# An adaLN block on eight cores: the FFN gate moved from the weights to the result, and the last modulation section summed and turned to columns earlier

## The chip, the cores and the metric

The kernel runs on all 8 cores of one Trainium2 chip, every core with its own 128 of the 1024 token rows (2 batches of 512) and no exchange between cores. The metric is the device time of the slowest core in microseconds (us). PE is TensorE, DVE is VectorE, ACT is ScalarE, POOL is GpSimd; SP issues all DMAs.

## The reference

One transformer block with modulation. The modulation vector of a batch is cut into six sections of 512: shift, scale and gate for the attention, shift, scale and gate for the FFN.

```python
mod = (_silu(c) @ wmod).reshape(2, 6, 1, -1)
sa, ca, ga, sb, cb, gb = mod[:, 0], ..., mod[:, 5]
ga = (2 * (ga >= 0) - 1) * jnp.maximum(jnp.abs(ga), 0.25)   # gb in the same way
h = _layernorm(x) * (1 + ca) + sa
x = x + ga * attention(h)        # 32 heads, low-rank q and kv, rotary part, 4096 x 512 output weight
h = _layernorm(x) * (1 + cb) + sb
x = x + gb * (h @ W.T + bias + lora(h))   # W 512 x 512; lora is two products through a width of 128
```

`gb` has one value for each output column, so the gate can be multiplied into the columns of `W`, of the bias and of the second LoRA matrix, or into the result.

## The kernel before, in words

Each engine's program is an order written out by hand; semaphores tie them together. All data is float32; products of the attention are made of high and low parts (`f32r`), so a logical product is three matmuls (hi·lo, lo·hi, hi·hi).

**Slots.** The 32 heads are 32 slots, in 8 groups of 4. In slot i PE forms the scores of head i (L465), turns the probabilities of head i-3 (`turn_probs`, L487), and in the slots of a group also makes the next group's queries, weighs the latents with the probabilities (`weigh_latents`, L498), makes the values of an earlier group (`values`, L513) and projects head i-10 (`project`, L526). DVE takes the row maxima, the low parts `pt_lo` and `v_lo`, the rotary part; ACT takes the exponentials and the high parts `pt_hi`, `v_hi`, `wo_hi`; POOL normalises probabilities (L1204) and forms the low part of the output weights (`wo_lo`, L1196).

**Modulation.** A section's sum over the 512 inputs is four chunks on DVE (`sum_chunk`, L663 to L668), each 128x512, put into slots by `SUMMED_IN` (L50); the sum over the 128 partitions is left to PE, by a product with a column of ones. For a shift or a scale that is `mod_columns` (L340), four products of one column each; for a gate `mod_rows` (L347). The gate of the FFN is finished in three DVE steps, put into slots by `GATE_STEPS` (L46).

**After the last slot.** PE turns heads 29, 30 and 31, projects heads 22 and 23 between them, makes the values of group 6, weighs the latents of group 7 and projects the rest. The last four heads go into two halves of the score banks (`project_last_group`, L542). Then come the columns of the FFN's scale and shift, `mod_columns` twice (L617 to L618), and five dummy products, `keep_warm` (L392). DVE adds the gated attention to x (L902 to L914), takes mean and variance, normalises (L922); PE turns the rows (L624); DVE and ACT scale and shift them (L927, L1137); PE does LoRA's first product (L631), the FFN product and LoRA's second one in three column pieces of 256, 128 and 128 (L638, L642). DVE adds each piece to x2 (L936), SP stores it.

**The gate before.** POOL multiplies bias and the four chunks of the FFN weight by the gate (L1222, L1225) and adds the gated bias to x2 (L1227). DVE multiplies LoRA's second matrix by it (L932). PE's first FFN piece waits for each weight chunk (L637).

Of the kernel before, what the change touches and what calls it, by code (L numbers as in the profile page):

```python
# [14 lines left out]
HC = H // P  # L15
# [27 lines left out]

GATE_A_AT, GATE_B_AT = 6, 19

GATE_STEPS = (7, 10, 14), (20, 22, 27)  # L46

SUM_AT = {GATE_A: 0, SHIFT_B: 1, GATE_B: 2, SCALE_B: 0}

SUMMED_IN = {GATE_A: (-2, -1, 0, 0), SHIFT_B: (10, 11, 11, 12), GATE_B: (15, 15, 18, 18), SCALE_B: (23, 26, 30, 31)}  # L50


def build(nc, x, c_col, w_lat, g_lat_q, g_lat_k, wq_pack, rope_pack, wv_pack, wo_pack, w_mod,
# [8 lines left out]
    with ctx:  # L62
# [3 lines left out]
        def sem(name):  # L66
            return ctx.enter_context(nc.semaphore(name))
# [129 lines left out]
                             "o_done"))  # L197
        chunk_summed = sem("chunk_summed")
        mod2_ready = sem("mod2_ready")
        o_half, w_ffn_gated = sem("o_half"), sem("w_ffn_gated")  # L200
        wo_lo_dve, gate_size = sem("wo_lo_dve"), sem("gate_size")
        pv_half, mod_summed, mod_used, extra_copied, gate_abs, gate_ready, lora_b_ready = (
            sem(n) for n in ("pv_half", "mod_summed", "mod_used", "extra_copied", "gate_abs", "gate_ready",
# [132 lines left out]
        def _(pe):  # L336
# [189 lines left out]
            def project(m):  # L526

                g, h = divmod(m, GH)
                if h == 0:
                    pe.wait_ge(v_hi_ready, g + 1)  # L530
                    pe.wait_ge(v_lo_ready, g + 1)
                if m == 0:

                    pe.wait_ge(extra_copied, 1)
                pe.wait_ge(*wo_split_by(m))
                cols, r = slice(h * P, (h + 1) * P), m % WO_RING
                hi, lo = values_of(g)
                mm(o_bank[:, :], lo[:, cols], wo_hi[:, r, :], start=(m == 0), stop=False)  # L538
                mm(o_bank[:, :], hi[:, cols], wo_lo[:, r, :], start=False, stop=False)  # L539
                mm(o_bank[:, :], hi[:, cols], wo_hi[:, r, :], start=False, stop=(m == NH - GH - 1)).then_inc(o_done, 1)  # L540
# [61 lines left out]
            project(first_left)  # L602
            turn_probs(NH - 2)
            project(first_left + 1)
            turn_probs(NH - 1)
            values(G - 2)
            weigh_latents(G - 1, pt_hi)
            weigh_latents(G - 1, pt_lo)
            project(first_left + 2)
# [2 lines left out]
                project(m)  # L612
            project_last_group()

            pe.wait_ge(v_lo_ready, G)
            pe.wait_ge(mod_summed, 6)
            mod_columns(v_bank, 0, SUM_AT[SCALE_B])  # L617
            mod_columns(v_bank, HC, SUM_AT[SHIFT_B]).then_inc(mod_used, 1)  # L618
            keep_warm(KEEP_WARM_LATE, q_bank)


# [11 lines left out]
            for k, cols in enumerate(PIECES):  # L633
                bank = ffn_bank(k)
                for c in range(HC):
                    if k == 0:
                        pe.wait_ge(w_ffn_gated, c + 1)  # L637
                    mm(bank, h2[:, c, :], w_ffn_sb[:, c, cols], start=(c == 0), stop=False)  # L638
                if k == 0:
                    pe.wait_ge(lora_ready, 1)  # L640
                    pe.wait_ge(lora_b_ready, 2)
                mm(bank, lora_h[:, :], lora_b_sb[:, cols], start=False, stop=True).then_inc(ffn_done, 1)  # L642

        @block.vector
        def _(dve):
# [282 lines left out]
                                mod_col[:, 3, c:c + 1], ALU.mult, ALU.add).then_inc(h2_dve, 1)  # L928

            dve.wait_ge(gate_ready, 2)  # L930
            dve.wait_ge(lora_b_ready, 1)
            v.tensor_tensor(lora_b_sb[:, :], lora_b_sb[:, :], gates[:, 1, :], ALU.mult).then_inc(lora_b_ready, 1)  # L932
            dve.wait_ge(xb_ready, 1)
            for k, cols in enumerate(PIECES):
                dve.wait_ge(ffn_done, k + 1)
                v.tensor_tensor(y[:, cols], ffn_bank(k), x2[:, cols], ALU.add).then_inc(y_ready, 1)  # L936

        @block.scalar
        def _(act):
# [175 lines left out]
            split_wo(NH - 7)  # L1115
            probs_high(NH - 2)
            split_wo(NH - 6)
            probs_high(NH - 1)
            values_high(G - 2)
            split_wo(NH - 5)  # L1120
# [7 lines left out]
            a.activation(table[:, :], ssq[:, 0:1], ACT.Sqrt)  # L1128
            act.wait_ge(var2_ready, 1)
            a.activation(sd[:, 0:1], mv[:, 0, 1:2], ACT.Sqrt, bias=eps_ln[:, :]).then_inc(sd2_ready, 1)  # L1130
            act.wait_ge(mod_used, 3)
            a.activation(mod_col[:, 2, :], v_bank[:, 0:HC], ACT.Identity, bias=ones[:, 0:1]).then_inc(mod2_ready, 1)
            a.activation(mod_col[:, 3, :], v_bank[:, HC:2 * HC], ACT.Copy).then_inc(mod2_ready, 1)
            act.wait_ge(turned2, 2)
            act.wait_ge(mod2_ready, 2)
            for c in range(2, HC):
# [5 lines left out]
        @block.gpsimd  # L1142
        def _(pool):
            gp = nc.gpsimd
            chain = [0]

            def link(ins):
                chain[0] += 1
                ins.then_inc(pool_step, 1)
                pool.wait_ge(pool_step, chain[0])  # L1150

            gp.memset(ones[:, :], 1.0).then_inc(ones_ready, 1)
            gp.memset(eps_ln[:, :], EPS_LN).then_inc(ones_ready, 1)  # L1153
            part = [wm_a[:, 0, k, 0:H // 2] for k in range(HC)]
            total = mod_sum[:, 0, 0:H // 2]
            pool.wait_ge(scale_act, 2)
            gp.tensor_tensor(total, part[0], part[1], ALU.add).then_inc(scale_added, 1)

            def rope_low(g):

                pool.wait_ge(rope_hi_ready, g + 1)
                raw = rope_in[:, g % RAW_WQ]
                gp.tensor_tensor(wl[:, g % W_RING, :, KVR:P], raw[:, 0], wh[:, g % W_RING, 0, :, KVR:P].bitcast(fp32),  # L1163
                                 ALU.subtract).then_inc(rope_lo_ready, 1)

                pool.wait_ge(rope_lo_ready, 2 * g + 1)
                gp.tensor_tensor(wh[QRB:P, g % W_RING, 1, :, KVR:P], raw[QRB:P, 1],
                                 wh[QRB:P, g % W_RING, 1, :, KVR:P].bitcast(fp32), ALU.subtract).then_inc(rope_lo_ready, 1)
                pool.wait_ge(rope_lo_ready, 2 * g + 2)

            def rope_keys(k):

                tiles, _, _ = key_half(k)
                half = RD // 2
                pool.wait_ge(k_rope_copied, k + 1)
                gp.tensor_tensor(kp[:, tiles, KVR:P], k_raw[:, tiles, :], ropek[:, 0, tiles, :], ALU.mult)
                gp.tensor_tensor(k_rot[:, tiles, 0:half], k_raw[:, tiles, half:RD], ropek[:, 1, tiles, 0:half], ALU.mult)
                link(gp.tensor_tensor(k_rot[:, tiles, half:RD], k_raw[:, tiles, 0:half], ropek[:, 1, tiles, half:RD],
                                      ALU.mult))
                gp.tensor_tensor(kp[:, tiles, KVR:P], kp[:, tiles, KVR:P], k_rot[:, tiles, :],  # L1180
                                 ALU.add).then_inc(k_roped, 1)

            rope_low(0)
            pool.wait_ge(ld_rope, 32)
            rope_keys(0)
            rope_keys(1)
            rope_low(1)

            pool.wait_ge(kp_ready, 2)
            gp.tensor_copy(kc[:, :, 0:KVR], kp[:, :, 0:KVR]).then_inc(kc_ready, 1)  # L1190
            pool.wait_ge(kc_ready, 1)
            gp.tensor_tensor(kc[:, :, KVR:P], kp[:, :, 0:KVR], kc[:, :, 0:KVR].bitcast(fp32),
                             ALU.subtract).then_inc(kc_ready, 1)
            def wo_low(m):
                pool.wait_ge(wo_hi_ready, m + 1)
                gp.tensor_tensor(wo_lo[:, m % WO_RING, :], wo_in[:, m // GH % 2, m % GH, :],  # L1196
                                 wo_hi[:, m % WO_RING, :].bitcast(fp32), ALU.subtract).then_inc(wo_lo_ready, 1)

            for i in slots():
                g, r = divmod(i, GH)  # L1200
                n = i - 1
                if n >= 0 and not on_vector(n):
                    pool.wait_ge(rec_ready, n + 1)
                    gp.tensor_tensor(probs[:, n % PROBS, :], probs[:, n % PROBS, :],  # L1204
                                     row_rec[:, n % PROBS:n % PROBS + 1].broadcast_to((P, S)),
                                     ALU.mult).then_inc(normed, 1)
                if i + 1 in (2, 3):
                    rope_low(i + 1)
                if i >= WO_LAG:
                    wo_low(i - WO_LAG)  # L1210
                if i - 1 in ABSORBED_IN:
                    rope_low(ABSORBED_IN[i - 1])


            for m in range(NH - WO_LAG, NH):
                if not split_on_vector(m):
                    wo_low(m)


            pool.wait_ge(gate_ready, 2)  # L1220
            pool.wait_ge(ld_bias, 16)
            link(gp.tensor_tensor(bias_b[:, :], bias_b[:, :], gates[:, 1, :], ALU.mult))  # L1222
            pool.wait_ge(ld_ffn, 16)
            for c in range(HC):
                gp.tensor_tensor(w_ffn_sb[:, c, :], w_ffn_sb[:, c, :], gates[:, 1, :], ALU.mult).then_inc(w_ffn_gated, 1)  # L1225
            pool.wait_ge(xn2_ready, 2)
            gp.tensor_tensor(x2[:, :], x2[:, :], bias_b[:, :], ALU.add).then_inc(xb_ready, 1)  # L1227

# [70 lines left out]
```

## Time and profile before

| | us |
|---|---|
| median of 3 runs | 177.51 |
| lowest and highest | 176.3, 178.69 |
| profiled execution, span of the slowest core (7) | 173.2 |
| spans of the eight cores | 170.4 to 173.2 |

The profiled execution is given by its span, from its first instruction to its last; no other time of it is stated. The median of the runs is 4.3 us above that span. The page and the trace show core 7 unless said otherwise. Every PE product in float32 is listed as two matmul instructions.

### The profile page before, as it was taken

How to read it: one execution, taken by the hardware profiler on the slowest of the kernel's cores; microseconds unless marked ns; L12 is line 12 of the kernel's file. 1: busy time of each engine (PE TensorE's matmuls, PEld its weight loads, DVE VectorE, ACT ScalarE, POOL GpSimd, SP SyncE). 2: the span in 40 equal slices, each digit the busy share in tenths (PEclk: the TensorE clock that was granted, in tenths of full speed). 3: DMA queues.
4: the chain of work that ended last, by engine and by line, in shares of the span. 5: the costliest groups of instructions: out<-in, count | busy, mean ns of one | idle time of the engine just before them, and what ended most of it. 6: DMA issues, size and time to landing. Idle time of an engine off the chain costs nothing.

```text
span 173.2 us, 2700 instructions; the slowest of 8 cores (170.4 to 173.2 us)
## 1 busy us (share of the span) xinstructions
PE 158.2 (91%) x879; PEld 129.4 (75%) x879; DVE 130.5 (75%) x267; ACT 103.5 (60%) x236; POOL 90.2 (52%) x93
## 2 busy tenths in 40 slices
PE   7936999999899997899979989999999999999594
PEld 7935999766678676677868768687788877789494
DVE  2195636996978589976898599889789899579812
ACT  6240645576676689546764765886976878770300
POOL 1010032644584738554865756757748787659800
PEclk9995579999999999789999999999999999999879
DMA  5899889999653910083254300792679805200001
GB/s 78 141 376 303 265 290 272 336 257 358 219 195 62 325 58 0 0 182 121 45 202 142 163 2 0 150 316 83 250 134 349 303 0 212 91 0 4 0 2 61
DMA packets 11726, 27.48 MB, mean 159 GB/s; under 512 B 1728, under 2 KB 3392, under 8 KB 10560
## 3 DMA queue, kind: packets, MB, share of 16 engines
q1 hardware_dynamic: 11712, 27.30, 51.1%
q8 instruction: 7, 0.11, 0.3%
q14 instruction: 7, 0.06, 0.1%
HBM read 27.04 MB, written 0.26 MB: 158 GB/s over the span
## 4 chain that ended last, share of the span: by engine, by line
PE 64%; DVE 19%; DMA 5%; ACT 4%; issue 3%; SPq 3%
PE ps L509 8%; DMA wm_a<-in_w_mod 5%; PE ps L495 5%; PE ps L357 5%; PE ps L479 4%; PE ps L358 4%; PE ps L538 4%; PE ps L482 3%; PE ps L485 3%; DVE q_sin L736 3%; PE ps L540 3%; PE ps L523 3%; PE ps L539 3%; PE ps L399 2%; PE ps L638 2%
## 5 line engine op out<-in xcount | busy, mean ns | idle before, releaser
L1196 POOL TENSOR_TENSOR wo_lo<-wo_in,wo_hi 128x512 fp32r<-128x512 f32 x29 | 38.8, 1339 | 17.4 <-ACT wo_hi L1057 17.4
L1204 POOL TENSOR_TENSOR probs<-probs,row_rec 128x512 f32<-128x512 f32 x25 | 26.0, 1040 | 26.5 <-DVE row_rec L837 26.0
L869 DVE TENSOR_REDUCE neg_max<-ps 128x1 f32<-128x512 f32 x32 | 21.8, 682 | 10.2 <-PE ps L485 10.2
L1095 ACT ACTIVATE probs<-ps,neg_max 128x512 f32<-128x512 f32 x32 | 22.0, 689 | 12.0 <-DVE neg_max L869 11.8
L1077 ACT ACTIVATE pt_hi<-ps 128x512 fp32r<-128x512 f32 x32 | 19.2, 600 | 10.1 <-PE ps L495 9.7
L846 DVE TENSOR_TENSOR pt_lo<-ps,pt_hi 128x512 fp32r<-128x512 f32 x32 | 21.9, 686 | 2.7 <-ACT pt_hi L1077 2.4
L1057 ACT ACTIVATE wo_hi<-wo_in 128x512 fp32r<-128x512 f32 x32 | 19.9, 629 | 0.1
L495 PEld LDWEIGHTS ps<-ident,probs 128*128 128x128 f32 x128 | 15.9, 141 | 5.0 <-DVE probs L840 0.7
L495 PE MATMUL ps<-ident,probs 128*128 128x128 f32 x128 | 19.2, 272 | 0.2 <-DVE pt_lo L846 0.2
L479 PE MATMUL ps<-kt_hi,q_hi 128*128 128x512 f32 x32 | 14.4, 451 | 0.0
L538 PE MATMUL ps<-wo_hi,v_lo 128*128 128x512 f32 x28 | 12.3, 438 | 2.3 <-issue 2.2
L395 PE MATMUL ps<-ones 128*128 128x128 f32 x66 | 13.1, 372 | 1.0 <-POOL eps_ln L1153 1.0
L1163 POOL TENSOR_TENSOR wl<-rope_in,wh 128x256 fp32r<-128x256 f32 x8 | 5.8, 729 | 15.1 <-ACT wh L983 15.1
L357 PE MATMUL ps<-wq_in 128*128 128x64 f32 x64 | 13.2, 288 | 0.6 <-DVE wh L724 0.6
L668 DVE SCALAR_TENSOR_TENSOR mod_sum<-wm,s_col,mod_sum 128x512 f32<-128x512 f32 x12 | 12.8, 1062 | 0.4
L482 PE MATMUL ps<-kt_hi,q_lo 128*128 128x512 f32 x32 | 12.9, 402 | 0.0
L485 PE MATMUL ps<-kt_lo,q_hi 128*128 128x512 f32 x32 | 12.8, 400 | 0.0
L395 PEld LDWEIGHTS ps<-ones 128*128 128x128 f32 x66 | 12.0, 278 | 1.0 <-POOL eps_ln L1153 1.0
L357 PEld LDWEIGHTS ps<-wq_in 128*128 128x128 f32 x64 | 9.8, 188 | 2.7 <-DVE wh L724 0.8
L540 PE MATMUL ps<-wo_hi,v_hi 128*128 128x512 f32 x28 | 11.3, 402 | 0.0
L539 PE MATMUL ps<-wo_lo,v_hi 128*128 128x512 f32 x28 | 11.0, 393 | 0.0
L358 PE MATMUL ps<-wq_in 128*64 128x64 f32 x64 | 10.5, 246 | 0.0
(164 smaller groups left out, 349.7 us busy)
## 6 DMA issues: line engine op xcount, KB each, us to landing
wo_in<-in_wo_pack SPq DMA_DIRECT2D x8, 1024.0 KB, 7.6
wq_in<-in_wq_pack SPq DMA_DIRECT2D x8, 512.0 KB, 6.8
wm<-in_w_mod SPq DMA_DIRECT2D x16, 256.0 KB, 6.8
wm_a<-in_w_mod SPq DMA_DIRECT2D x8, 256.0 KB, 7.3
rope_in<-in_rope_pack SPq DMA_DIRECT2D x8, 256.0 KB, 7.2
wv_in<-in_wv_pack SPq DMA_DIRECT2D x8, 256.0 KB, 4.0
w_ffn_sb<-in_w_ffn SPq DMA_DIRECT2D x1, 1024.0 KB, 10.8
x_rest<-in_x SPq DMA_DIRECT2D x3, 256.0 KB, 9.5
```

Of the source, the lines that this page charges most:

```text
L357: mm(bank[:, h * P:h * P + KVR], wq_in[:, g % RAW_WQ, h, 0:P], w_k, start=True, stop=True)
L395: mm(bank[:, 0:P], ones[:, :], ones[:, :], start=True, stop=True)
L479: mm(bank[:, :], q_hi[:, g % 2, cols], kt_hi[:, :], start=True, stop=False)
L495: last = turn(t_bank[i % 2][:, j * P:(j + 1) * P], probs[:, i % PROBS, j * P:(j + 1) * P], ident[:, :])
L538: mm(o_bank[:, :], lo[:, cols], wo_hi[:, r, :], start=(m == 0), stop=False)
L846: v.tensor_tensor(pt_lo[:, g % 2, :, h, :], t_bank[i % 2][:, :].rearrange("p (j q) -> p j q", q=P), pt_hi[:, g % 2, :, h, :].bitcast(fp32) ...
L869: v.reduce_max(neg_max[:, i % PROBS:i % PROBS + 1], s_bank[i % 2][:, :], AX_X, negate=True).then_inc(max_ready, 1)
L1057: a.activation(wo_hi[:, m % WO_RING, :], wo_in[:, m // GH % 2, m % GH, :], ACT.Copy).then_inc(wo_hi_ready, 1)
L1077: a.activation(pt_hi[:, g % 2, :, h, :], t_bank[i % 2][:, :].rearrange("p (j q) -> p j q", q=P), ACT.Copy).then_inc(t_hi_ready, 1)
L1095: a.activation(probs[:, i % PROBS, :], s_bank[i % 2][:, :], ACT.Exp, bias=neg_max[:, i % PROBS:i % PROBS + 1], accum_out=row_sum[:, i % PR ...
L1196: gp.tensor_tensor(wo_lo[:, m % WO_RING, :], wo_in[:, m // GH % 2, m % GH, :], wo_hi[:, m % WO_RING, :].bitcast(fp32), ALU.subtract).then_ ...
L1204: gp.tensor_tensor(probs[:, n % PROBS, :], probs[:, n % PROBS, :], row_rec[:, n % PROBS:n % PROBS + 1].broadcast_to((P, S)), ALU.mult).the ...
```

## The change

- `SUMMED_IN` puts the chunks of the FFN's scale at slots 23, 24, 26, 27 (before 23, 26, 30, 31); `GATE_STEPS` puts the three steps of the FFN gate at slots 20, 21, 22 (before 20, 22, 27).
- After the last slot PE makes the values of group 6 first, then the columns of scale and shift, now in `q_bank`, and only then turns the last head. ACT copies the columns ahead of the last head's high part.
- The four POOL multiplications of the FFN weight and DVE's multiplication of LoRA's matrix are dropped. DVE multiplies each result piece by the gate and then adds x2.

```diff
-GATE_STEPS = (7, 10, 14), (20, 22, 27)
+GATE_STEPS = (7, 10, 14), (20, 21, 22)
-... SCALE_B: (23, 26, 30, 31)}
+... SCALE_B: (23, 24, 26, 27)}
 # PE, after the last slot
             project(first_left + 1)
+            values(G - 2)
+            pe.wait_ge(q_hi_ready, queries_by(G - 1))
+            pe.wait_ge(q_lo_ready, queries_by(G - 1))
+            pe.wait_ge(mod_summed, 6)
+            mod_columns(q_bank, 0, SUM_AT[SCALE_B])
+            mod_columns(q_bank, HC, SUM_AT[SHIFT_B]).then_inc(mod_used, 1)
             turn_probs(NH - 1)
-            values(G - 2)
 ...
             project_last_group()
-            pe.wait_ge(v_lo_ready, G)
-            pe.wait_ge(mod_summed, 6)
-            mod_columns(v_bank, 0, SUM_AT[SCALE_B])
-            mod_columns(v_bank, HC, SUM_AT[SHIFT_B]).then_inc(mod_used, 1)
+            pe.wait_ge(mod2_ready, 2)
             keep_warm(KEEP_WARM_LATE, q_bank)
 # PE, FFN
-                    if k == 0:
-                        pe.wait_ge(w_ffn_gated, c + 1)
+                    if k == 0 and c == 0:
+                        pe.wait_ge(ld_ffn, 16)
 # DVE, end
-            dve.wait_ge(lora_b_ready, 1)
-            v.tensor_tensor(lora_b_sb[:, :], lora_b_sb[:, :], gates[:, 1, :], ALU.mult).then_inc(lora_b_ready, 1)
-            dve.wait_ge(xb_ready, 1)
             for k, cols in enumerate(PIECES):
                 dve.wait_ge(ffn_done, k + 1)
-                v.tensor_tensor(y[:, cols], ffn_bank(k), x2[:, cols], ALU.add).then_inc(y_ready, 1)
+                link(v.tensor_tensor(y[:, cols], ffn_bank(k), gates[:, 1, cols], ALU.mult))
+                dve.wait_ge(xb_ready, 1)
+                v.tensor_tensor(y[:, cols], y[:, cols], x2[:, cols], ALU.add).then_inc(y_ready, 1)
 # ACT, between probs_high(NH - 2), split_wo(NH - 6) and probs_high(NH - 1); before it stood ahead of h2
+            act.wait_ge(mod_used, 3)
+            a.activation(mod_col[:, 2, :], q_bank[:, 0:HC], ACT.Identity, bias=ones[:, 0:1]).then_inc(mod2_ready, 1)
+            a.activation(mod_col[:, 3, :], q_bank[:, HC:2 * HC], ACT.Copy).then_inc(mod2_ready, 1)
             probs_high(NH - 1)
 # POOL
-            for c in range(HC):
-                gp.tensor_tensor(w_ffn_sb[:, c, :], w_ffn_sb[:, c, :], gates[:, 1, :], ALU.mult).then_inc(w_ffn_gated, 1)
```

## Rows read from the trace of the kernel before

**Rows 1.** Spans and granted clock (share of full) of two cores.
```profile
core 2: 170.4 us, clock 0.959
core 7: 173.2 us, clock 0.951
```

**Rows 2.** The page's chain that ended last, shares by engine.
```profile
PE 64%; DVE 19%; DMA 5%; ACT 4%; issue 3%; SPq 3%
```

**Rows 3.** The chain in order of time: start us, length us, engine, output, line.
```profile
147.31 0.63 PE ps L495 x4
...
148.83 1.91 PE ps L509 x8
...
154.31 0.42 DVE wo_lo L857
...
155.59 0.69 DVE x L902
...
161.46 1.24 DVE xn L922
...
170.93 0.29 DVE y L936
```

**Rows 4.** Timeline of PE after the last slot: start us, us; idle before in brackets.
```profile
146.66 0.40 PE L540 MATMUL ps<-wo_hi,v_hi 128*128 128x512 f32 x1
...
147.77 1.06 PE L523 MATMUL ps<-x_sb,wv_in 128*128 128x128 f32 x8
148.62 1.20 PE L509 MATMUL ps<-pt_hi,kc 128*128 128x512 f32 x4
...
157.49 0.28 PE L558 MATMUL ps<-wo_hi,v_hi 128*128 128x256 f32 x1
157.61 1.84 PE L343 MATMUL ps<-ones,mod_sum 128*128 128x1 f32 x16
159.31 1.36 PE L395 MATMUL ps<-ones 128*128 128x128 f32 x10
162.75 0.82 PE L624 MATMUL ps<-ident,xn 128*128 128x128 f32 x4 [2.08 <-DVE xn L922]
```

**Rows 5.** Timeline of ACT: the high part of head 31.
```profile
147.97 0.60 ACT L1077 ACTIVATE pt_hi<-ps 128x512 fp32r<-128x512 f32 x1 [0.46 <-PE ps L495]
```

**Rows 6.** Timeline of DVE: slot 25's maximum, slot 31's chunk.
```profile
126.08 0.69 DVE L869 TENSOR_REDUCE neg_max<-ps 128x1 f32<-128x512 f32 x1 [1.16 <-PE ps L485]
...
144.43 1.54 DVE L668 SCALAR_TENSOR_TENSOR mod_sum<-wm,s_col,mod_sum 128x512 f32<-128x512 f32 x1
```

**Rows 7.** Timeline after the projections, DVE's lines and POOL's.
```profile
155.08 1.74 POOL L1222 TENSOR_TENSOR bias_b<-bias_b,gates 128x512 f32<-128x512 f32 x1
...
156.31 1.06 DVE L903 TENSOR_TENSOR x<-x,x_own 128x512 f32<-128x512 f32 x1
...
156.90 5.65 POOL L1225 TENSOR_TENSOR w_ffn_sb<-w_ffn_sb,gates 128x512 f32<-128x512 f32 x4
...
157.86 0.93 DVE L914 TENSOR_TENSOR x<-x,y 128x256 f32<-128x256 f32 x1
...
159.38 0.82 DVE L914 TENSOR_TENSOR x<-x,y 128x256 f32<-128x256 f32 x1
```

**Rows 8.** DVE lines: one by form (busy us, mean ns), one min/median/max ns.
```profile
L740 DVE TENSOR_TENSOR qs<-q_cos,q_sin 128x256 f32<-128x256 f32 x7 | 3.0, 426 | 0.2
...
L922 DVE TENSOR_SCALAR xn<-x,mv,rs x2: 403/816/1230, 161.5 to 162.6; 128x256 f32<-128x256 f32 x2
```

**Rows 9.** Stretches of core 7, PE: length, busy (instructions), granted clock, DMA share, GB/s.
```profile
11.00:13.40 2.40, 2.01 (x17) 0.95 1.02 324
...
157.60:159.30 1.70, 1.70 (x18) 1.00 0.00 0
...
160.70:162.70 2.00, 0.00 (x0) 1.00 0.00 0
...
163.40:166.60 3.20, 3.20 (x16) 0.50 0.00 0
```

More of the change, by code:

```diff
@@ L44 @@
 GATE_A_AT, GATE_B_AT = 6, 19
-GATE_STEPS = (7, 10, 14), (20, 22, 27)
+GATE_STEPS = (7, 10, 14), (20, 21, 22)
 SUM_AT = {GATE_A: 0, SHIFT_B: 1, GATE_B: 2, SCALE_B: 0}
-SUMMED_IN = {GATE_A: (-2, -1, 0, 0), SHIFT_B: (10, 11, 11, 12), GATE_B: (15, 15, 18, 18), SCALE_B: (23, 26, 30, 31)}
+SUMMED_IN = {GATE_A: (-2, -1, 0, 0), SHIFT_B: (10, 11, 11, 12), GATE_B: (15, 15, 18, 18), SCALE_B: (23, 24, 26, 27)}
 def build(nc, x, c_col, w_lat, g_lat_q, g_lat_k, wq_pack, rope_pack, wv_pack, wo_pack, w_mod,
@@ L199, in build @@
         mod2_ready = sem("mod2_ready")
-        o_half, w_ffn_gated = sem("o_half"), sem("w_ffn_gated")
+        o_half = sem("o_half")
         wo_lo_dve, gate_size = sem("wo_lo_dve"), sem("gate_size")
@@ L640, in _ @@
                     pe.wait_ge(lora_ready, 1)
-                    pe.wait_ge(lora_b_ready, 2)
+                    pe.wait_ge(lora_b_ready, 1)
                 mm(bank, lora_h[:, :], lora_b_sb[:, cols], start=False, stop=True).then_inc(ffn_done, 1)
@@ L1130, in _ @@
             a.activation(sd[:, 0:1], mv[:, 0, 1:2], ACT.Sqrt, bias=eps_ln[:, :]).then_inc(sd2_ready, 1)
-            act.wait_ge(mod_used, 3)
-            a.activation(mod_col[:, 2, :], v_bank[:, 0:HC], ACT.Identity, bias=ones[:, 0:1]).then_inc(mod2_ready, 1)
-            a.activation(mod_col[:, 3, :], v_bank[:, HC:2 * HC], ACT.Copy).then_inc(mod2_ready, 1)
             act.wait_ge(turned2, 2)
@@ L1222, in _ @@
             link(gp.tensor_tensor(bias_b[:, :], bias_b[:, :], gates[:, 1, :], ALU.mult))
-            pool.wait_ge(ld_ffn, 16)
-            for c in range(HC):
-                gp.tensor_tensor(w_ffn_sb[:, c, :], w_ffn_sb[:, c, :], gates[:, 1, :], ALU.mult).then_inc(w_ffn_gated, 1)
             pool.wait_ge(xn2_ready, 2)
```

## The prediction

> **What bounds the kernel now.** I read the spans of the cores first: the slowest needs 173.2 us, the fastest 170.4, with granted clocks of 0.951 and 0.959 [rows 1], so the change has to be judged on a core like core 7. Then the chain that ended last: PE carries 64% of it and DVE 19% [rows 2]. Reading the same chain in order of time shows that the two take turns. Until 146.9 us PE issues without a pause worth naming. From 147.31 the chain is the turn of the last head, the latents, then (154.31) DVE's last split of output weights, and from 155.59 on DVE alone: adds, statistics, normalisation up to 162.7; then PE's FFN and DVE's last piece at 170.93 [rows 3]. So an edit pays by what it does to PE from 146.9 to 153, or to DVE from 155.6 to 162.7, and nearly nothing anywhere else. The timelines of the engines in these stretches give the prices.
>
> **The sums in slots 21 to 31.** The gate's middle step moves from slot 22 to 21, its last from 27 to 22; chunks 1, 2, 3 of the scale move from slots 26, 30, 31 to 24, 26, 27. The work is the same, so only DVE's place in each slot matters. Slot 24 gets a chunk more: it falls in front of slot 25's maximum, ahead of which DVE idled 1.16 us waiting for scores, and a second idle of 0.25 stands before it; a chunk is at most some 1.54 us there [rows 6]. That leaves up to 0.2 us of delay to a maximum that has more than a slot of slack before PE needs its exponential. Price 0, and 0.2 if that cover fails. Slots 30 and 31 lose their chunk; the chunk of slot 31 ran from 144.43 and was what held back the low part of head 29, and so the turn of head 31 at 147.31, 0.42 us after PE could have issued it (146.66 plus the 0.23 between two such products) [rows 3, 4, 6]. That stall goes. No DMA is moved.
>
> **The columns move onto PE's path.** Before, 16 matmul instructions of one column ran from 157.61 to 159.31, 1.70 us (0.106 each), while DVE was adding: free [rows 4]. Now PE does, after head 23: values of group 6, columns, turn of head 31. Values start at 146.66 + 0.23 = 146.89 and take 148.62 - 147.77 = 0.85, to 147.74 [rows 4]; columns 1.70, to 149.44. The turn of head 31 starts there instead of at 147.31: 2.13 us later. What follows hangs on that turn: ACT's high part started 0.66 after it (147.97) and ended at 148.57, and at 148.62 PE began to weigh the latents [rows 4, 5]. Formerly the values of group 6 filled exactly that gap; now it is idle PE time. So the weighing starts at 150.75. ACT waits for the columns ahead of this high part, for its two copies (about 0.3 us together), but the columns end some 0.6 us before the turn is done, which covers them. Behind them on ACT wait the high parts of values 6 and of two output weights, 1.8 us, done by about 152.3; PE needs the first of them after the two weighings (1.91 us in the chain [rows 3]), at 152.7. From here all comes as before, **2.13 us later**. The bounds: not under 1.70, the columns alone, unless they hid in a stall, and the only stall there (0.42) is counted; not over 2.13 + 0.6 if ACT's queue should bind as well.
>
> **The FFN weight's gate leaves POOL.** POOL multiplied until 162.55 and was needed by nobody before 165.9: no direct gain. But beside it DVE's ops with two SBUF inputs took long: 0.93 and 0.82 for 128x256 (L914), where the same shape took 0.426 on average in slots (L740); the first half of the normalisation took 1.230, the second, when POOL was through, 0.403 [rows 7, 8]. Each of the three is on the chain. Relief: 0.50 + 0.39 + 0.83 = **1.72 us**. The later half normalisation then ends in time, as PE takes the first two turns meanwhile. A fourth long op, L903 with 1.06 us, gains nothing in my sum: it overlaps POOL's multiplication of the bias, which stays (155.08 to 156.82), and the rest of it, from 156.82 to 157.37, is 0.55 us, about what a free op of 512 would still need [rows 7].
>
> The Trainium skill (SBUF — State Buffer, section "SBUF: two separate sides") says that DVE and POOL take one shared pair of ports by an exclusive lock: who starts first holds it for the whole instruction, the other stands still. By that rule L903 stays at 1.06, as the bias holds the pair first; if the two shared the pair in parts instead, the end of the overlap with the weight's multiplication would give back some 0.2 us, and the sum would be 0.2 lower.
>
> PE could come to bind the adds: the second half of the last heads' result is there at 157.8 (before the shift). DVE would ask for it at 157.86 + 0.34 = 158.2, so it does not, by 0.4 us [rows 4, 7]. Bounds of the relief: 0 if the slow ops were slow for another reason; 1.95 with L903's part.
>
> **The result is gated in two steps.** The last piece is now a multiplication (0.29, as the add at 170.93 [rows 3]) and an add of the same shape, with a hand-over of 0.03: **+0.32 us**. For the first two pieces it is hidden: they need about 0.9 and 0.6 us, and 1.1 us lies between pieces. The dropped multiplication of LoRA's matrix ran in DVE's idle time: 0.
>
> **Sum.** +2.13 - 1.72 + 0.32 = **+0.73 us**: span 173.9. This execution's span is 4.3 us under the median of the runs; adding the same to the median gives **178.2 us**, +0.4%. Three runs of the same kernel spread from 176.3 to 178.69, so this is no change that a measurement can tell; about 2%, 3.6 us, is where it could.
>
> **What PE's clock may do.** This is the unknown with two signs. Before, the clock fell late: in the 3.2 us from 163.4 to 166.6 PE was busy all the time at 0.50, 1.2 GHz. Ahead of it stood 1.70 us of columns at full clock, 1.4 us of dummies, and 2.0 us of idle PE [rows 4, 9]. Half the clock over 3.2 us of bound PE work costs up to 1.6 us. At the start of the kernel the same thing is seen: from 11.0 to 13.4, PE busy 2.01 us with columns and the first dummies, the clock fell just before the end (0.95 as mean) [rows 9].
>
> **The rivals.**
> - *A, the sum.* Idle time ahead of the turn of x stays near 2 us (columns gone, dummies 1.7 us earlier, relief 1.7), so the late fall stays. 178.2, with the runs' scatter 177.0 to 179.4. Chance 0.50.
> - *B, the clock falls at the columns (slower).* After the change columns, a turn and 0.85 us of idle PE stand together at 147.7 to 150.7, amid the stretch that PE bounds. For: the early fall followed columns. Against: the 1.70 us of columns from 157.6 ran at 1.00 throughout. If it falls there, 3.2 us of weighing and projecting run at half, up to 1.6 us: 179.8. Chance 0.17. Should it stay low for 7 us or more, the loss passes 3 us and the time 181.3: over 2% slower, chance 0.07.
> - *C, the clock holds at the end (faster).* Between projections and turn there are now only dummies at full width and a pause of 1.9 instead of 2.08 us. If that is enough, the 1.6 us come back: 176.6. For: the fall came only after columns and pause together. Against: the pause is hardly shorter. Chance 0.18.
> - *D, no relief.* The long adds are not POOL's doing, or the adds wait for the second half after all: +2.13 + 0.32 = 2.45, 180.0. Against: the two halves of the same op, 1.230 beside POOL and 0.403 after it. Chance 0.08.
>
> **How the numbers follow.** The likeliest, A, gives 178.2. Range 175.8 to 180.5: below, C with the extra 0.2 and scatter; above, B's and D's centres and 0.5 of scatter. Faster by over 2% (under 174.0): 0.04, the far end of C. Slower by over 2% (over 181.1): 0.07 from long B and 0.02 from B and D together, 0.09. Within: 0.87.
>
> **What would show it.** In the profile after: 16 one-column matmuls near 147.7 with the turn of head 31 at about 149.4, and an idle of PE of some 0.7 us before L509's last eight; L914 at 0.42 each and L922's first half near 0.4; L903 still near 1.06; PE idle near 1.9 us before L624; the granted clock at 1.00 from 147 to 155 (else B) and at 0.50 after the turn (else C); two ops of 0.29 at the very end. The prediction fails if the turn comes much earlier than 149, if L914 stays near 0.9, or if the clock's low stretch is elsewhere.

## The result and the profile after

The changed kernel takes 180.19 us (median of 4 runs, 179.85 to 180.87) against 178.1 us of the kernel before (176.3 to 179.26): ratio 1.018, 95% interval 1.0111 to 1.0249. It is slower; 178.2 us and no telling change were forecast. Any kernel here falls into a slower state now and then, so the ratios, and the medians of the experiments, are of executions outside it, and a ratio need not be the quotient of the two medians above.

The page names core 3 as slowest, with 177.9 us. Its first slot took 8.0 us where other cores need about 4, so it is no measure of the change. Core 7 is: in both profiles its slot 0 begins at 38.1 us and its slot 21 at 113.4, and it ends 3.6 us later. Spans of the cores:

```profile
core 0: 175.5 us, clock 0.951
...
core 3: 177.9 us, clock 0.942
core 4: 171.2 us, clock 0.980
...
core 7: 176.8 us, clock 0.942
```

The stretches of core 7, each a difference between the starts of two rows (a row maximum is DVE's TENSOR_REDUCE of a slot; pt_lo of head 31 is DVE's row of that low part, L846 before and L849 after, which starts within 0.02 us of PE's weighing of head 31):

```
                                              before   after   difference
slot 21's maximum to slot 31's                 29.60    30.83    +1.2
slot 31's maximum to pt_lo of head 31           5.62     8.04    +2.4
pt_lo of head 31 to x times gate (L902/L905)    6.99     8.28    +1.3
x times gate to normalisation (L922/L925)       5.87     4.95    -0.9
normalisation to turn of x (L624/L627)          1.29     0.47    -0.8
turn of x to the end of the span               10.45    10.80    +0.35
```

Two of these six lines had no place in the likeliest case: the first, in the slots, and the third, where the clock fell. The timeline of PE after the last slot, core 7, answers to [rows 4]:

```profile
149.29 1.84 PE L343 MATMUL ps<-ones,mod_sum 128*128 128x1 f32 x16
151.00 0.63 PE L495 MATMUL ps<-ident,probs 128*128 128x128 f32 x4
152.32 1.25 PE L509 MATMUL ps<-pt_hi,kc 128*128 128x512 f32 x4 [0.69 <-ACT pt_hi L1079]
153.37 1.91 PE L509 MATMUL ps<-pt_lo,kc 128*128 128x512 f32 x4
155.07 0.63 PE L538 MATMUL ps<-wo_hi,v_lo 128*128 128x512 f32 x1
```

The columns take 1.71 us ahead of the last head's turn, and PE then stands idle for 0.69 us. From 153.37 on the matmuls are long: a projection product takes 0.63 us that took 0.40. PE's clock in these stretches (length, busy, granted clock, DMA share, GB/s), core 7:

```profile
149.80:151.40 1.60, 1.60 (x16) 1.00 0.05 21
151.60:152.20 0.60, 0.03 (x1) 1.00 0.00 0
152.20:153.20 1.00, 0.88 (x4) 1.00 0.00 0
153.40:156.60 3.20, 3.20 (x10) 0.50 0.00 0
157.00:162.40 5.40, 5.40 (x38) 1.00 0.01 3
163.80:165.80 2.00, 0.08 (x1) 1.00 0.00 0
167.00:170.20 3.20, 3.20 (x14) 0.50 0.00 0
```

The granted clock is the number behind the bracket, 1.00 for 2.4 GHz. There are two low stretches of 1.2 GHz, where the kernel before had one [rows 9]: behind the columns and ahead of the FFN. The relief of DVE is there as well, with L903, L914 and L922 of before as L906, L917 and L925 (against [rows 7, 8]):

```profile
161.29 1.06 DVE L906 TENSOR_TENSOR x<-x,x_own 128x512 f32<-128x512 f32 x1
...
162.85 0.43 DVE L917 TENSOR_TENSOR x<-x,y 128x256 f32<-128x256 f32 x1
...
163.86 0.41 DVE L917 TENSOR_TENSOR x<-x,y 128x256 f32<-128x256 f32 x1
...
165.53 0.73 DVE L925 TENSOR_SCALAR xn<-x,mv,rs 128x256 f32<-128x256 f32 x2
...
174.21 0.29 DVE L936 TENSOR_TENSOR y<-ps,gates 128x128 f32<-128x128 f32 x1 [0.50 <-PE ps L645]
174.54 0.29 DVE L938 TENSOR_TENSOR y<-y,x 128x128 f32<-128x128 f32 x1
```

And the slots, DVE and POOL of core 7 around slot 24 after the change, whose maximum came 1.3 us later against slot 21's than before (11.10 against 9.84):

```profile
121.67 1.51 DVE L670 TENSOR_SCALAR mod_sum<-wm,s_col 128x512 f32<-128x512 f32 x1
123.10 0.15 DVE L840 RECIPROCAL row_rec<-row_sum 128x1 f32<-128x1 f32 x1
123.29 1.32 DVE L843 TENSOR_SCALAR probs<-probs,row_rec 128x512 f32<-128x512 f32 x1
...
127.86 1.38 DVE L739 TENSOR_TENSOR q_sin<-qs,ropeq 128x128 f32<-128x128 f32 x1
...
121.61 2.72 POOL L1198 TENSOR_TENSOR wo_lo<-wo_in,wo_hi 128x512 fp32r<-128x512 f32 x2
```

The last line is two splits; the second of them by itself, and then the same pair in the kernel before:

```profile
122.86 1.47 POOL L1198 TENSOR_TENSOR wo_lo<-wo_in,wo_hi 128x512 fp32r<-128x512 f32 x1
```

```profile
122.82 0.49 DVE L840 TENSOR_SCALAR probs<-probs,row_rec 128x512 f32<-128x512 f32 x1
...
123.13 1.31 POOL L1196 TENSOR_TENSOR wo_lo<-wo_in,wo_hi 128x512 fp32r<-128x512 f32 x1 [0.71 <-ACT wo_hi L1057]
```

DVE's normalisation of head 23 (L843), 0.49 us wherever nothing is in its way, took 1.32. Before, POOL's split started 0.31 us behind it; now it starts 0.43 us ahead of it. The chunk (1.51 us, 0.95 before) and one op of the rotary part (1.38 us, 0.28 before) also stand behind a split that had started first. PE felt it in slot 26, where it waited 0.70 us for the rotated queries and then 0.59 us ahead of a product that reads `v_lo`; the row gives no releaser ("issue"), but DVE finished `v_lo` at 131.10:

```profile
129.96 0.66 PE L389 MATMUL ps<-ident,qs 128*128 128x128 f32 x4 [0.70 <-DVE qs L743]
131.21 0.47 PE L538 MATMUL ps<-wo_hi,v_lo 128*128 128x512 f32 x1 [0.59 <-issue]
```

### The profile page after: what moved, and what is told of

It reads as the page before. It is cut to its first block, busy times and chain, and to the rows that moved or that the text cites. A ratio compares the mean times of both kernels' runs of the same rounds, so it can differ in the third digit from the quotient of the medians.

```text
span 177.9 us, 2700 instructions; the slowest of 8 cores (171.2 to 177.9 us)
## 1 busy us (share of the span) xinstructions
PE 158.5 (89%) x879; PEld 128.4 (72%) x879; DVE 128.6 (72%) x269; ACT 103.7 (58%) x236; POOL 85.0 (48%) x89
## 4 chain that ended last, share of the span: by engine, by line
PE 58%; DVE 15%; SPq 10%; DMA 7%; issue 4%; ACT 4%
PE ps L509 8%; DMA wq_in<-in_wq_pack 7%; PE ps L357 6%; PE ps L495 5%; PE ps L358 5%; PE ps L479 4%; PE ps L538 3%; PE ps L482 3%; PE ps L485 3%; DVE q_sin L739 3%; SPq L300 3%; PE ps L540 3%; PE ps L539 3%; PE ps L389 2%; DVE neg_max L872 2%
## 5 line engine op out<-in xcount | busy, mean ns | idle before, releaser
L849 DVE TENSOR_TENSOR pt_lo<-ps,pt_hi 128x512 fp32r<-128x512 f32 x32 | 21.9, 685 | 5.6 <-ACT pt_hi L1079 5.3
L357 PE MATMUL ps<-wq_in 128*128 128x64 f32 x64 | 14.8, 317 | 1.6 <-DMA wq_in<-in_wq_pack 1.6
L357 PEld LDWEIGHTS ps<-wq_in 128*128 128x128 f32 x64 | 11.3, 214 | 4.5 <-DMA wq_in<-in_wq_pack 1.8
L671 DVE SCALAR_TENSOR_TENSOR mod_sum<-wm,s_col,mod_sum 128x512 f32<-128x512 f32 x12 | 12.1, 1005 | 0.4
L395 PE MATMUL ps<-ones 128*128 128x128 f32 x66 | 10.9, 326 | 1.0 <-POOL eps_ln L1155 1.0
L358 PE MATMUL ps<-wq_in 128*64 128x64 f32 x64 | 11.5, 267 | 0.0
L395 PEld LDWEIGHTS ps<-ones 128*128 128x128 f32 x66 | 10.0, 237 | 1.0 <-POOL eps_ln L1155 1.0
```

The lines of the kernel that those rows point to most:

```text
L357: mm(bank[:, h * P:h * P + KVR], wq_in[:, g % RAW_WQ, h, 0:P], w_k, start=True, stop=True)
L358: last = mm(bank[0:QRB, h * P + KVR:(h + 1) * P], wq_in[:, g % RAW_WQ, h, P:QR], w_k, start=True, stop=True)
L395: mm(bank[:, 0:P], ones[:, :], ones[:, :], start=True, stop=True)
L849: v.tensor_tensor(pt_lo[:, g % 2, :, h, :], t_bank[i % 2][:, :].rearrange("p (j q) -> p j q", q=P), pt_hi[:, g % 2, :, h, :].bitcast(fp32) ...
```

## The experiments

Theory 1: the change is three separate parts, slots (+1.3), columns on PE's path (+2.1, and a fall of the clock behind them), gating (-1.4). The rival: slots and columns are free or nearly so, and all of the difference is the clock late in the kernel. Line numbers are those of the kernel before.

**One part at a time.** Four kernels, made of the parts of the diff above.

```diff
e1_gate:          only POOL's, DVE's and PE's edits of the gating
e2_slots:         only SUMMED_IN and GATE_STEPS
e3_old_slots:     the changed kernel, SUMMED_IN and GATE_STEPS as before
e4_late_columns:  the changed kernel, columns and ACT's copies where they were
```

> Only the gating of the result, with the slots and the columns as in the kernel before. Theory 1 (the change is three separate parts: slots +1.3 us, columns on PE's path +2.1 and a clock that falls there, gating -1.4): slot 21's to slot 31's row maximum stays at 29.6 us, the long adds L914 fall from 0.9 to 0.42 and the first half of the normalisation from 1.23 to 0.4, 1.7 us less, 0.3 more at the end: span 1.4 us shorter; as PE's pause ahead of the turn of x shrinks from 2.1 to 0.3 us with the columns still in it, the clock may hold, and then another 1.5 us go: 174.6 to 176.7 by the median of before. Rival (the relief is small and the time of the change is all the clock's late fall): within 0.5 us of before.

> Only the new slots of the chunks and of the gate's steps. Theory 1: the stretch from slot 21's to slot 31's maximum grows from 29.6 to 30.9 us, as after the change, the free slots 30 and 31 give back 0.2 to 0.4 us after the last slot: +1.0 us in all. Rival (my prediction's step: DVE's place in the slots costs 0 to 0.2 us; the longer stretch after the change has another cause): 0 to -0.4 us.

> The whole change but with the slots of the kernel before: columns early, result gated. Theory 1: 1.3 us faster than the changed kernel, that is about +0.8 to +1.0 us against before, with the clock still falling after the columns on most cores; without any fall about -1.7 us. Rival (columns need the earlier sum, the turn of the last head waits for slot 31's chunk): equal to the changed kernel or slower.

> The whole change but with the columns where they were, after the last projection. Theory 1: the turn of the last head comes 2.1 us earlier against the last slot than after the change, the clock stays at full speed from there to the projections' end on all eight cores, span from slot 31's maximum to the end 1.4 us under before's 30.2 (28.8) or 27.3 if the late fall goes as well; slots +1.3: in all -0.1 to -1.6 us against before. Rival (the early columns are free, as the last head's turn had a stall ahead of it): no faster than the changed kernel.

```
                  us     ratio (95%)                slots    31 to      normal.   turn to   falls behind /
                                                    21-31    pt_lo 31   to turn   end       ahead of FFN
before            175.9                             29.6     5.62       1.28      10.3      0 / 8 of 8
changed           180.2  1.018  (1.011 to 1.025)    30.8     8.03       0.47      9.2/10.8  5 / 4
e1_gate           173.7  0.985  (0.975 to 0.995)    29.6     5.62       0.47      9.2       0 / 0
e2_slots          176.8  1.006  (1.001 to 1.011)    30.8     5.40       1.28      10.3      0 / 8
e3_old_slots      177.1  1.006  (1.001 to 1.011)    29.6     7.83       0.47      9.2/10.8  0 / 3
e4_late_columns   173.6  0.986  (0.978 to 0.994)    30.8     5.42       0.47      9.2       0 / 1
```

(Before and the four share one chip except the line "changed", which has its own 178.1 as before. The last column counts cores with a low clock 7 to 13 us, and 17 to 26 us, behind slot 31's maximum. 9.2/10.8: without and with a fall; all of before and of e2 have one. A few cores leave the typical value of the slots, see below; two of e2 end at 11.3 and 11.5.) The parts are separate: the slots cost 1.2 us and give 0.2 back behind the last slot, the columns 2.2 us (7.83 - 5.62), the gating saves 0.9 and 0.8 us on DVE. The rival falls with e2 and with e1. Two things did not come as expected: the clock fell behind the early columns on no core of e3, where most were expected (taken up below), and e4 gained more than the 0.1 to 1.6 us expected. A surprise is e1's last column: with the gated result alone no core's clock fell ahead of the FFN, and 1.6 us more went (10.8 to 9.2 with the two-step end in both). PE's pause there, core 3:

```profile
155.50 1.84 PE L343 MATMUL ps<-ones,mod_sum 128*128 128x1 f32 x16
157.20 1.36 PE L395 MATMUL ps<-ones 128*128 128x128 f32 x10
158.90 0.76 PE L624 MATMUL ps<-ident,xn 128*128 128x128 f32 x4 [0.34 <-DVE xn L922]
```

The pause is 0.34 us, where before had 2.08 [rows 4]. In the changed kernel the columns no longer stand in it, and it is 2.1 us again.

**What holds the clock ahead of the FFN.** `KEEP_WARM_LATE = 0` in e1_gate.

> The gated result alone (old slots, late columns), and the five dummy products ahead of the turn of x left out, so that PE stands idle 1.7 us there instead of 0.33. Theory (in the gated kernel the late columns and the dummies together fill PE's pause, and that is why its clock held on all eight cores): the low stretch ahead of the FFN is back on most cores, turn of x to the end 10.7 instead of 9.2 us on these, span +1.5 us against the gated kernel. Rival (the clock held only since the relief shortened the pause; dummies don't matter): 9.2 us on all cores, as fast as the gated kernel.

Measured: 174.9 us, 0.993 (0.989 to 0.998). All eight cores fell, the turn of x to the end took 10.7 to 11.9 us. Core 3 again:

```profile
155.96 1.84 PE L343 MATMUL ps<-ones,mod_sum 128*128 128x1 f32 x16
159.35 0.76 PE L624 MATMUL ps<-ident,xn 128*128 128x128 f32 x4 [1.55 <-DVE xn L922]
```

So the gating's gain has two halves: DVE's relief, and the short pause that the relief, the late columns and the dummies make together. A short pause does not rule the fall out: of the kernels with columns, dummies and a pause of 0.32 to 0.35 us, e1 and e14 had it on no core, e4 and e19 on one of eight each. With the long pause of 2.1 us the count goes with what stands ahead: columns and dummies, as before (before, e2, e5, e6, e13), and the clock fell on 40 of 40 cores; dummies alone (changed kernel twice, e3, e18, e7, e17), and it fell on 24 of 48.

**Which part of the slots.**

> Only the gate's steps moved to slots 20, 21, 22; the chunks stay at 23, 26, 30, 31. Theory S (the 1.2 us of the slots come from the moved steps: they shift POOL's work so that slot 23's chunk and the normalisation on DVE, both from SBUF to SBUF, stand behind POOL's ops): stretch from slot 21's to slot 31's maximum 30.5 us or more, span +1.0. Rival theory K (they come from chunk 1 in slot 24, which delays the rotary part of slot 25): 29.6 us as before, span within 0.3.

> Only the chunks moved to slots 23, 24, 26, 27; the gate's steps stay at 20, 22, 27. Theory S: stretch from slot 21's to slot 31's maximum 29.6 to 29.9 us, span -0.2 to -0.4 by the freed slot 31. Theory K: 30.8 us, span +1.0. If both this and the steps alone show a part, the cost is shared.

Measured: e5 177.1 us, 1.004 (0.999 to 1.010); e6 177.2 us, 1.006 (1.001 to 1.010). Slot 21's to slot 31's maximum: e5 30.4 on seven cores and 29.6 on core 7; e6 31.1 on all. In the stretch the steps alone cost 0.8 us, the chunks alone 1.5 and both together 1.2, so neither theory stands alone and the cost is not a sum of the parts' work. In each case one of the seven normalisations on DVE is long. The line's minimum, median and maximum in ns, first for e5 on core 0:

```profile
L840 DVE TENSOR_SCALAR probs<-probs,row_rec x7: 485/486/1322, 65.2 to 146.7; 128x512 f32<-128x512 f32 x7
```

The same line of e5 on core 7:

```profile
L840 DVE TENSOR_SCALAR probs<-probs,row_rec x7: 485/486/487, 63.3 to 145.5; 128x512 f32<-128x512 f32 x7
```

And of e6 on core 0:

```profile
L840 DVE TENSOR_SCALAR probs<-probs,row_rec x7: 486/486/1311, 63.4 to 144.4; 128x512 f32<-128x512 f32 x7
```

In e6 the long one is in slot 28, not 24; there POOL's split starts 0.54 to 0.56 us ahead of it, on all eight cores. Even e1_gate, which touches no slot, had it in slot 28 on three cores (2, 6 and 7; 30.7 to 30.9 us instead of 29.6). Core 0 of e1, where DVE was first:

```profile
134.76 0.49 DVE L840 TENSOR_SCALAR probs<-probs,row_rec 128x512 f32<-128x512 f32 x1
134.82 1.57 POOL L1195 TENSOR_TENSOR wo_lo<-wo_in,wo_hi 128x512 fp32r<-128x512 f32 x1 [0.72 <-ACT wo_hi L1056]
```

and core 7, where DVE's row starts 0.04 us ahead of POOL's and DVE nevertheless came second:

```profile
134.05 1.62 DVE L840 TENSOR_SCALAR probs<-probs,row_rec 128x512 f32<-128x512 f32 x1
134.09 1.29 POOL L1195 TENSOR_TENSOR wo_lo<-wo_in,wo_hi 128x512 fp32r<-128x512 f32 x1 [0.70 <-ACT wo_hi L1056]
```

This is another case than slot 24 of the changed kernel, where the starts lie 0.43 us apart: here they all but coincide, and who goes first decides whether DVE needs 0.49 or 1.62 us (POOL 1.57 or 1.29). The one that goes first keeps the length that it has alone. That fits the Trainium skill (SBUF — State Buffer, "SBUF: two separate sides"): an exclusive lock on a shared pair of ports, held for the whole instruction. The winner can be read from the starts, but not from their order alone. In twelve profiles (before, changed kernel twice, e1 to e4, e7, e11, e17 to e19; 96 cores) DVE's row in slot 28 starts 39 to 63 ns ahead of POOL's. With a lead of 47 ns or less DVE came second on all 16 cores, with 49 ns or more it came first on all 65, and at 48 ns it came second on 7 of 15.

**Deciding the race.** POOL waits, ahead of its split, for DVE's normalisation in those slots:

```diff
+                if n >= 0 and on_vector(n):
+                    pool.wait_ge(*normed_by(n))
                 if i >= WO_LAG:
                     wo_low(i - WO_LAG)
```

> The new slots alone, plus one wait: in the slots where DVE normalises a head itself, POOL starts its next split of output weights only after DVE has normalised. Theory (the slots' cost is DVE's 128x512 SBUF op standing behind POOL's op, which started a moment earlier): no normalisation on DVE over 0.5 us on any core, slot 24's maximum at +9.8 to +10.4 us from slot 21's instead of +11.1, slot 31's at 29.6 to 30.2 instead of 30.8, span 0.6 to 1.2 us under the slots-only kernel's. Rival (the cost lies in DVE's total work or in the rotary part of slot 25): slot 31's maximum stays at 30.8.

> The gated result alone (old slots, late columns) plus the same wait on POOL. Theory: the three cores that had 30.7 to 30.9 us between slot 21's and slot 31's maximum with the gated result alone (DVE's normalisation of slot 28 at 1.62 us instead of 0.49) come to 29.6 as the other five; slowest core's span about 1.1 us shorter, tails as before at 27.2 to 27.5: 0.979 of before. Rival (POOL's waiting delays the output weights' low parts and PE with them): 29.8 us or more on all cores.

Measured: e13 (on top of the new slots) 176.2 us, 0.999 (0.995 to 1.004), the stretch 30.0 us on seven cores, 30.2 on the other; no normalisation over 0.49 us on any core. e14 (on top of e1) 171.9 us, 0.976 (0.972 to 0.981), the stretch 29.6 on all eight cores. By time e14 and e1 are not clearly apart, as their intervals overlap; in the trace the three late cores gain 1.1 to 1.3 us. The normalisation's collision accounts for 0.8 of the slots' 1.2 us; the other 0.4 stays in slots 25 and 26, where an op of the rotary part (1.38 us) is still caught.

**The bias multiplication.** e14, and the multiplication of the bias ahead of POOL's last two splits:

```diff
             for m in range(NH - WO_LAG, NH):
+                if m == NH - 5:
+                    pool.wait_ge(gate_ready, 2)
+                    pool.wait_ge(ld_bias, 16)
+                    link(gp.tensor_tensor(bias_b[:, :], bias_b[:, :], gates[:, 1, :], ALU.mult))
                 if not split_on_vector(m):
                     wo_low(m)
```

> As the kernel with gated result and the wait on POOL, and POOL's multiplication of the bias moved into its pause ahead of its last two splits. Theory (L903, 1.06 us, stands behind that multiplication): L903 at 0.69, start of the last heads' add chain to normalisation 4.95 -> 4.6 us, span 0.4 us shorter than without. My prediction's other reading (0.2 by shares of a port): half of that. Rival (the freed time is lost as the second half of the last heads' result comes late): unchanged.

Measured: 171.9 us, 0.974 (0.968 to 0.980), not to be told from e14 by time; in the trace x times gate to normalisation fell from 4.95 to 4.58 us on all cores, and L903 from 1.06:

```profile
L903 DVE TENSOR_TENSOR x<-x,x_own x1: 693/693/693, 157.0 to 157.0; 128x512 f32<-128x512 f32 x1
```

The whole 0.37 us came back, as a lock held by the bias multiplication would have it, not half of it. This kernel and e14 are faster than both the kernel before and the changed one.

**The clock behind the columns.** The changed kernel with `keep_warm(3, s_bank[0])` behind `turn_probs(NH - 1)`, twice; the changed kernel again; e3 again; and a kernel with late columns and, in the early ones' place, `keep_warm(6, q_bank)`:

> The changed kernel with three dummy products (six matmul instructions, some 0.65 us) behind the turn of the last head, in PE's pause. If the clock falls there because of the pause behind the columns: no low stretch within 15 us of slot 31's maximum on any core, span about 1.3 us shorter than the changed kernel's on the cores that had the fall, 2.0 us below it by the median together with chance differences. If the columns themselves are what lets it fall: low stretches at 7 to 9 us behind slot 31's maximum on about half of the cores as before, and the time within 0.5 us of the changed kernel's.

> The changed kernel a second time, for the clock: in its first profile the clock fell 7 to 9 us behind slot 31's maximum on five of eight cores, while with the old slots (same columns, same pause) it fell on none and with dummies in the pause on none. If that is a property of the kernel: again about half of the cores. If it is chance: anything from none to eight, and the dummies' effect remains open.

> New slots, gated result, columns after the last projection; in the early columns' place six dummy products of 128 columns (12 matmul instructions, about 1.6 us), with the same pause behind the turn of the last head. If the one-column matmuls let the clock fall: no low stretch 7 to 9 us behind slot 31's maximum on any core. If the pause does it, or the delay: on 5 or 6 of 8 cores as in the changed kernel.

> The changed kernel with three dummies in the pause, a second time. If they hold the clock: again no core with a low stretch at 7 to 9 us behind slot 31's maximum. If the first zero was chance: some cores with it, half of them if the dummies do nothing.

> Early columns and gated result with the old slots, a second time, no dummies. If the early columns let the clock fall wherever they stand: some cores with a low stretch at 7 to 9 us now. If it needs the new slots' timing: none, as before.

```
                                               us      cores that fell    pt_lo 31 to x times gate
                                                       behind columns     without / with the fall
changed kernel (5), again e15_after_again (6)  180.2, 178.1   11 of 16    6.98 / 8.27 to 8.54
old slots, e3 (0) and e18 (3)                  177.1, 177.9    3 of 16    6.98 / 8.29 to 8.56
dummies in the pause, e7 (0) and e17 (0)       178.3, 177.8    0 of 16    6.98
wide dummies for columns, e19                  175.8           0 of 8     6.99
```

The fall costs 1.3 to 1.6 us. The pause is needed for it: with the pause filled, and all else in the same place, none of 16 cores fell. That the one-column matmuls are needed as well is less sure. With 128 columns in each matmul and the same pause none of 8 fell, but that is one profile, its weighing of head 31 comes 0.4 us earlier (7.63 against 8.03), and such a shift may matter: with the old slots the same instructions stood 1.2 us earlier and 3 of 16 cores fell instead of 11 of 16, for which the runs show no reason. The zero of e3, which e18 did not repeat, shows what one profile is worth. The 40 of 40 against 24 of 48 ahead of the FFN point the same way as e19.

Ratios: e7 1.012 (1.005 to 1.020), e15 1.011 (1.005 to 1.017); e17, e18 and e19 are single runs. By time e7 is not to be told from the changed kernel as e15 measured it, so the 2.0 us that e7's expectation gave the dummies did not show; their effect is in the trace only. In e7 and e17 the late fall came on 3 and 5 cores, and one such core is enough to set the time.

The second profile of the changed kernel also shows the slots again: 30.8 us on three cores, 30.0 on one, and 31.9 to 32.0 on four, where the pair of slot 28 went the wrong way on top of that of slot 24.

## Why the prediction was wrong, step by step

- **Sums in the slots, priced at 0 (0.2 if the cover fails): the step that failed.** It measured +1.2 us by the row maxima on every core but one (0.6 there); e2 by itself has it too. I looked for idle time of DVE in front of a maximum [rows 6] and let a chunk take its place. The chunk in slot 24 stayed within its price (0.74 us, at most 1.54 allowed) and PE's scores of slot 25 came on time, but I did not ask what the shift does to the order in which DVE and POOL reach SBUF. In the kernel before, the normalisations of heads 23, 27 and 31 were at 0.49 us with POOL's split starting 0.31, 0.05 and 0.38 us behind them. The moved steps put the split 0.43 us ahead of head 23's normalisation, and the chunk ahead of it and the rotary part behind it came second too. The long ops were in my own rows (a chunk at 1.54 us, 0.74 when free); I read them as the price of the chunk, not as a collision that can move.
- **Columns on PE's path, +2.13: right.** From slot 31's last score product to the turn of head 31 it was 4.99 us and is 7.17, +2.18. The stall that I let go was there as well: the new slots alone (e2) brought the turn 0.41 us forward, 0.42 forecast. In the table, 7.83 - 5.62 = 2.21 us with the old slots and 8.03 - 5.42 = 2.6 with the new ones, which no longer have the stall.
- **DVE's relief, -1.72: right.** 0.92 + 0.82 = 1.74 us. The free ops are 0.42 as taken from L740 [rows 8]. The first half of the normalisation is about 0.4.
- **L903 stays at 1.06: right,** and by the lock: once the bias multiplication is elsewhere it is 0.69. A free op of this shape needs that 0.69, not the 0.55 that I took for it; the sum did not use it.
- **Result gated in two steps, +0.32: right.** 174.21 to 174.54 plus the same 0.29 as before.
- **The clock.** Likeliest was one late fall and none behind the columns, with 0.17 for a fall there and a price of 1.6 us. It came on 11 of 16 cores and costs 1.3 to 1.6: the mechanism was named, its chance too low. Against it I had put the columns from 157.6 at 1.00 [rows 9]; but behind those stood dummies, not a pause. The late fall went on half of the cores (8 of 16), so rival C was half there too; a slowest core of eight seldom profits from that.
- **The sum.** Core 7: +1.2 + 2.4 + 1.3 - 1.7 + 0.35 = +3.5 us, with both falls. By the timed runs it is +2.1 us between the medians, 1.8% by the ratio and 1.1% the second time (e15); where one of the falls is missing, a core has 1.3 to 1.6 us less. That 180.19 lies within the stated range and near rival B's 179.8 is in part luck: B has the clock's fall, but the slots' cost was in no rival.
- **What I never asked** is what the parts are worth alone. The gating alone brings 1.5%, because the shortened pause also keeps the clock; moving the columns away opens that pause again and puts 2.2 us on PE.

## What to carry to other kernels

Before moving work between slots, list the DVE ops that POOL's can hold up (here normalisation, chunk, rotary part and the long adds) and POOL's ops beside them with their starts. A shift can turn the order of a pair that stood 0.31 us apart, as in slot 24. A pair whose starts all but coincide, as in slot 28, can go either way from core to core. One wait that fixes the order took 1.1 to 1.3 us off the cores that had lost it and made the stretch the same on all. Work that fills a waiting engine at no cost is not worth moving to a place where that engine is the bound, and by shortening a pause it may be what keeps TensorE's clock up. Cost the parts of a change separately: here one part was a gain of 1.5% (2.4% with the race decided) that the two others turned into a loss.

## What the runs showed of the hardware

- DVE's 128x512 normalisation needs 0.49 us ahead of POOL's split and 1.31 to 1.62 behind its start; POOL's split 1.29 first, 1.57 second. Where the two all but coincided, DVE came first on all 65 cores on which its row started 49 ns or more ahead of POOL's and on none of 16 with 47 ns or less, so cores that run the same program differed.
- TensorE's clock fell from 2.4 to 1.2 GHz behind 1.7 us of one-column matmuls, a turn and 0.69 us of idle on 11 of 16 cores (3 of 16 with the same instructions 1.2 us earlier), and on 0 of 16 with 0.65 us of dummies in that idle time. Ahead of the FFN it fell on 40 of 40 cores with columns, dummies and a pause of 2.1 us, on 8 of 8 with columns and a pause of 1.55 us, on 24 of 48 with dummies and a pause of 2.1 us, and on 2 of 32 with columns, dummies and a pause of 0.32 to 0.35 us.
- A low stretch in the middle of PE's bound work cost 1.3 to 1.6 us, one ahead of the FFN about 1.6 us (10.8 against 9.2).
